# Gate weights in two fp32r parts instead of three bf16 parts, with a new step order, in an eight-core transformer kernel

## The chip, the cores and the metric

The kernel runs on the 8 cores of one Trainium2 chip. Each core works on its own two sequences, and no core waits for another. The metric is the device time of the slowest core in microseconds (us), less is better.

## What is computed

Sixteen sequences of 256 rows and 128 columns go through six stages, each of which adds its result to the rows x: ffn0, attn0, ffn0, ffn1, attn1, ffn1. Every stage begins with a layer norm. A feed-forward stage is a mixture of 8 experts of which each row takes 2. The reference of ffn0, cut to what matters here:

```python
scores = sigmoid(xf @ gate_w.T)
biased = scores + expert_bias
_, sel = top_k(biased, 2)                      # equal values: the lower index first
top_scores = take_along_axis(scores, sel)
w_t = sum(where(sel == e, top_scores, 0.0))    # one weight for each row and expert
h = square(relu((xf * w_t[:, None]) @ wu.T))
acc = acc + h @ wd.T
```

ffn1 takes a softmax over the two largest gate values, has a hidden width of 512 instead of 256 for each expert, a relu instead of its square, and biases b1 and b2. The product with b2 needs the same gate weights.

## The kernel before

One core holds two sequences, called streams 0 and 1. The text of a stage is a Python generator for each engine, and every `yield` ends a step. The order in which an engine takes the steps of stream 0 (digit 0), stream 1 (digit 1) and the steps that prepare constants (digits 2 and 3) is written out as a string of digits for each engine in `TURNS` (L84 and on). Within one digit the order never changes. An engine works strictly in this order, so a step that waits holds up all that stand behind it. Semaphores carry the dependences between engines.

A feed-forward stage goes like this. VectorE makes the row statistics (L136, L140) and the centred rows (L147, or L151 in ffn1), GpSimd the reciprocal deviation `rstd` (L159, L161). TensorE transposes the rows (L168), ScalarE copies them out (L175), TensorE multiplies with the gate (L266), ScalarE takes the exponential (L314 or L318), which needs `rstd` in ffn0. VectorE splits x into a high and a low fp32r part (L403, L404).

Then comes what this text calls **the gate chain**, a row of small VectorE instructions on 128 partitions, each of which waits for the one before through `link`. In ffn0: L420 to L425 the sigmoid, the bias and the scaling; L428 and L429 compare all 8 by 8 pairs of experts (greater, and equal); L430 masks the ties by index; L432 adds ties and greater; L433 sums to a rank; L434 keeps ranks below 2. In ffn1: L437 to L440. In both, L442 and L445 take the weight w apart into three bf16 parts, each written three times: cast, subtract, cast, subtract, cast. TensorE transposes the 72 columns of parts (L274), ScalarE copies them to `wT` (L321), and `spread_weights` (L237) multiplies a stored 72x128 selection matrix of one expert with `wT`, which adds up the parts and repeats the weight of each row over all 128 partitions. ScalarE copies that to `wb` (L304), four times in a stage, two experts each.

The experts follow in steps j, 8 in ffn0 and 16 in ffn1. `up(j)` is six fp32r matmuls (L227 to L229), VectorE scales the result with `wb` (L379 in ffn0, L384 in ffn1), ScalarE makes `h_hi` and `h` (L333, L338), the rest `h_lo` is made by VectorE (L394, L397) or GpSimd (L356), and `down(j)`, in two steps, is six matmuls (L251, L252, L257). At the end L292 transposes back and L456 adds to x. There are 8 gate chains, two for each of four feed-forward stages.

The experts' weights are split once into high and low parts: ScalarE casts (L969), VectorE subtracts for ffn0 (L976 and L978, digit 3 of its string), GpSimd for ffn1 (digit 2 of its string). Another part of the preparation, digit 2 of VectorE's string, splits the bias b2 in the same way as the weights, one pass of L1056, L1058, L1060 for each part.

The attention stages use the matmuls L517 (projection), L528 and L548 (transposes), L538, L539, L566, L567 (scores), L510 (values) and L578 to L588 (output). GpSimd masks the exponentials of attn0 in eight steps `keep` (L664, L667).

## Time and profile before

| | us |
|---|---|
| median of 3 runs | 313.53 (313.18 to 313.73) |
| the profiled execution, its own time | 312.55 |
| its span on the slowest core, from the first to the last instruction | 310.8 |
| spans of the 8 cores | 307.2 to 310.8 |
| TensorE busy / VectorE busy / ScalarE busy / GpSimd busy | 264.6 / 233.3 / 192.4 / 135.4 |

The profiled execution is 0.98 us faster than the median of the three runs, and 1.75 us of its time lie around the span. Busy time of TensorE counts pipelined matmuls, whose ends are modelled. The granted clock of TensorE is 1.0 (2.4 GHz) or 0.5 (1.2 GHz); the page gives it in tenths for 40 slices of 7.77 us. In the lists of instructions the first number is the start in us from the beginning of the span, the second the duration.

### The profile page before, as it was taken

Reading aid. Unit: us, or ns where it says so; the run is one execution under the profiler, and the core shown is the slowest. Engines: PE = TensorE matmul, PEld = TensorE weight load, DVE = VectorE, ACT = ScalarE, POOL = GpSimd, SP = SyncE. Lnnn points to the kernel's source line nnn. Section 1 sums busy time; section 2 is a strip of 40 time slices with the busy share of each in tenths; the row PEclk is TensorE's granted clock in tenths of the full one; section 3 lists DMA queues with packets and bytes.
Section 4 is the critical chain, followed back from the end, with each engine's and each line's share of the span. In section 5 each row is a group of like instructions: output and inputs, shape, how many; then the busy total and the mean of one; then the engine's idle time right before and its main releaser. Section 6 shows DMA issues by size and latency. Waiting matters only on the chain.

```text
span 310.8 us, 5990 instructions; the slowest of 8 cores (307.2 to 310.8 us)
## 1 busy us (share of the span) xinstructions
PE 264.6 (85%) x1992; PEld 224.2 (72%) x1992; DVE 233.3 (75%) x856; ACT 192.4 (62%) x387; POOL 135.4 (44%) x182
## 2 busy tenths in 40 slices
PE   0389699668989889699999999978779789999995
PEld 0369488437756569588899999946656468999995
DVE  2799975589952488787999687866998847888572
ACT  1579489633646548486768678406528627587762
POOL 1024058860689706042555986431000104638653
PEclk9999779855557589989999999975555859999999
DMA  6999920000000000000499990000000000000000
GB/s 93 286 232 333 209 37 2 0 2 0 3 0 2 0 2 1 0 3 0 57 120 117 123 127 5 2 2 0 2 1 0 2 0 3 0 3 0 3 18 19
DMA packets 15688, 14.07 MB, mean 45 GB/s; under 512 B 1504, under 2 KB 13608, under 8 KB 15656
## 3 DMA queue, kind: packets, MB, share of 16 engines
q1 hardware_dynamic: 15656, 13.68, 25.4%
q8 instruction: 16, 0.26, 0.4%
q14 instruction: 16, 0.13, 0.1%
HBM read 12.36 MB, written 1.31 MB: 44 GB/s over the span
## 4 chain that ended last, share of the span: by engine, by line
PE 58%; DVE 21%; ACT 6%; issue 5%; POOL 5%; DMA 2%; SPq 0%; DVEq 0%; POOLq 0%; ACTq 0%
PE s_banks L227 6%; PE s_banks L257 6%; PE s_banks L228 6%; PE s_banks L229 6%; PE s_banks L251 5%; PE s_banks L252 5%; PE s_banks L510 5%; DVE s_junk L726 4%; PE s_banks L566 3%; PE s_banks L517 2%; DMA ffn_up_raw<-in_up 2%; PE s_banks L237 2%; PE s_banks L528 2%; PE s_banks L538 2%; DVE s_scaled L379 2%
## 5 line engine op out<-in xcount | busy, mean ns | idle before, releaser
L356 POOL TENSOR_TENSOR s_h_lo<-s_h,s_h_hi 128x512 fp32r<-128x512 f32 x56 | 73.7, 1327 | 69.2 <-ACT s_h L338 66.7
L333 ACT ACTIVATE s_h_hi<-s_scaled 128x512 fp32r<-128x512 f32 x96 | 59.7, 631 | 20.1 <-DVE s_scaled L384 14.8
L227 PE MATMUL s_banks<-s_x_hi,ffn_up_hi 128*128 128x256 f32 x192 | 61.0, 318 | 3.6 <-DVE s_scaled L384 1.3
L384 DVE SCALAR_TENSOR_TENSOR s_scaled<-s_banks,b,s_wb 128x256 f32<-128x256 f32 x128 | 54.2, 476 | 12.5 <-PE s_banks L229 8.3
L228 PE MATMUL s_banks<-s_x_lo,ffn_up_hi 128*128 128x256 f32 x192 | 56.1, 292 | 0.0
L229 PE MATMUL s_banks<-s_x_hi,ffn_up_lo 128*128 128x256 f32 x192 | 55.7, 290 | 0.0
L251 PE MATMUL s_banks<-s_h_hi,ffn_down_hi 128*128 128x256 f32 x192 | 50.5, 285 | 0.0
L252 PE MATMUL s_banks<-s_h_hi,ffn_down_lo 128*128 128x256 f32 x192 | 49.7, 282 | 0.0
L338 ACT ACTIVATE s_h<-s_scaled 128x512 f32<-128x512 f32 x76 | 47.1, 621 | 0.0
L227 PEld LDWEIGHTS s_banks<-s_x_hi,ffn_up_hi 128*128 128x128 f32 x192 | 39.0, 203 | 7.5 <-DVE s_scaled L384 3.0
L257 PE MATMUL s_banks<-s_h_lo,ffn_down_hi 128*128 128x256 f32 x192 | 40.2, 292 | 1.2 <-DVE s_h_lo L394 0.9
L228 PEld LDWEIGHTS s_banks<-s_x_lo,ffn_up_hi 128*128 128x128 f32 x192 | 38.9, 203 | 0.1
L229 PEld LDWEIGHTS s_banks<-s_x_hi,ffn_up_lo 128*128 128x128 f32 x192 | 38.7, 202 | 0.0
L251 PEld LDWEIGHTS s_banks<-s_h_hi,ffn_down_hi 128*128 128x128 f32 x192 | 36.3, 189 | 0.0
L252 PEld LDWEIGHTS s_banks<-s_h_hi,ffn_down_lo 128*128 128x128 f32 x192 | 36.3, 189 | 0.0
L159 POOL TENSOR_TENSOR s_vare<-s_mv,first 128x2 f32<-128x2 f32 x12 | 2.6, 215 | 76.7 <-DVE s_mv L140 76.3
L257 PEld LDWEIGHTS s_banks<-s_h_lo,ffn_down_hi 128*128 128x128 f32 x192 | 29.4, 189 | 3.1 <-DVE s_h_lo L394 1.2
L566 PE MATMUL s_banks<-s_q2T,s_kT 26*128 26x256 f32 x64 | 21.2, 521 | 3.3 <-ACT s_oT L597 2.3
L379 DVE SCALAR_TENSOR_TENSOR s_scaled<-s_banks,s_wb 128x512 f32<-128x512 f32 x32 | 21.4, 681 | 3.2 <-PE s_banks L229 1.8
L304 ACT COPY s_wb<-s_banks 128x512 f32<-128x512 f32 x32 | 18.6, 582 | 6.8 <-PE s_banks L237 6.6
L726 DVE CUSTOM_DVE_ANT_0 s_junk<-s_banks,mask,s_null_s 128x128 bf16<-128x128 f32 x64 | 22.8, 412 | 0.0
L510 PE MATMUL s_banks<-s_probs,s_v 128*32 128x256 f32 (+1 forms) x256 | 22.3, 503 | 0.0
(159 smaller groups left out, 533.4 us busy)
## 6 DMA issues: line engine op xcount, KB each, us to landing
ffn_up_raw<-in_up SPq DMA_DIRECT2D x4, 512.0 KB, 9.1
ffn_down_raw<-in_down SPq DMA_DIRECT2D x4, 512.0 KB, 10.1
table_k<-curves_dram SPq DMA_DIRECT2D x16, 128.0 KB, 7.9
table_q<-curves_dram SPq DMA_DIRECT2D x16, 128.0 KB, 9.9
ffn_up_raw<-in_up SPq DMA_DIRECT2D x4, 256.0 KB, 7.3
ffn_down_raw<-in_down SPq DMA_DIRECT2D x4, 256.0 KB, 7.2
curves_dram<-s_curves SPq DMA_DIRECT2D x4, 256.0 KB, 9.1
wqkv<-in_wqkv SPq DMA_DIRECT2D x2, 192.0 KB, 3.3
```

What stands on the lines that cost most here:

```text
L227: mm(u, f.up_hi[:, k, :], m.x_hi[:, :], start=True, stop=False)
L228: mm(u, f.up_hi[:, k, :], m.x_lo[:, :], start=False, stop=False)
L229: last = mm(u, f.up_lo[:, k, :], m.x_hi[:, :], start=False, stop=True)
L251: mm(y, f.down_hi[:, k, :], h, start=k == 0, stop=False)
L252: mm(y, f.down_lo[:, k, :], h, start=False, stop=False)
L257: q = mm(y, f.down_hi[:, k, :], h, start=False, stop=last and i == 1 and f.b2 is None)
L333: nc.scalar.activation(m.h_hi[:, j % NH, :], m.scaled[:, j % NS, :], rounded).then_inc(s.hi_full, 1)
L338: nc.scalar.activation(m.h[:, j % NH, :], m.scaled[:, j % NS, :], rounded).then_inc(s.h_full, 1)
L356: nc.gpsimd.tensor_tensor(m.h_lo[:, j % NH, :], m.h[:, j % NH, :], m.h_hi[:, j % NH, :].bitcast(fp32), ALU.subtract).then_inc(s.lo_pool, 1)
L384: i = v.scalar_tensor_tensor(out=m.scaled[:, j % NS, k * T:(k + 1) * T], in0=s.ps[:, j % NU, k * T:(k + 1) * T], scalar=f.b1[:, 2 * j + k: ...
L510: i = mm(o, w.v[:, t, h, :], w.probs[:, h // 2 % NPR, h % 2, lo:hi], start=t == 0, stop=t == 1)
L726: i = v.tensor_tensor_reduce(out=w.junk[:, h % NJ, lo:hi], in0=s.ps[:, h % 4, lo:hi], in1=f.bias_q(h, t), scale=1.0, scalar=least, op0=ALU ...
```

## The change

**Parts.** The gate weight is taken apart into two fp32r parts (high: a cast; low: one subtraction) instead of three bf16 parts. They are written five times, so that 80 rows of `wT` take the place of 72. `wT`, the split b2 and the selection matrix become fp32r. b2 is split in two passes instead of three.

**Ties.** The result of `is_equal` times the index mask and the result of `is_gt` stand side by side in one tile of 16 columns for each expert, and one reduction over 16 sums both. The addition L432 goes away. `is_equal` now comes first, `is_gt` behind its wait.

**Selection matrix.** `pick` has one column for each expert instead of 128 equal ones; the matmul reads that column 128 times with step 0. The cast of 1024 columns at the start (L1068) becomes one of 8, and the cast of the bf16 identity (L1066) goes.

**Order.** All four strings are made anew. The moves that matter for the text below:

- VectorE, first stage: the split of the second chunk of ffn0's weights (two steps, L976 and L978) stands behind the first gate chain instead of ahead of stream 0's x split. ScalarE copies the transposed rows (L175) ahead of its first cast, and takes L321 three casts earlier.
- VectorE, end of the first stage: the last `h_lo` of stream 0 stands ahead of the b2 split instead of behind it and one scaling step.
- GpSimd, first two stages: several of the weight splits for ffn1 come some steps later; two of them no longer stand ahead of attn0's first steps.
- GpSimd, end of attn0: the `rstd` of stream 0's second ffn0 stage stands behind the last three steps of stream 1's attention (the null products, and the last two `keep`), of which the last waits for stream 1's last exponential; before it stood ahead of them. A weight split (L976) that stood right behind the last `keep` comes some steps later. TensorE takes stream 0's L168 and L266 one group of L510 later.
- VectorE, stream 1's second ffn0 stage: the gate chain stands ahead of the `h_lo` of stream 0's last expert but one instead of behind it, and the x split three steps earlier. TensorE takes the transpose of the parts one `down` earlier, ScalarE the exponential two steps earlier.
- VectorE, stream 0's first ffn1 stage: the gate chain comes three steps earlier; stream 1's first ffn1 chain comes four steps later. TensorE's order in the attention and ffn1 stages shifts by one or a few steps in many places.

```diff
@@ -29,8 +29,9 @@
-NPARTS = 3
-WR = NPARTS * NPARTS * E
+NPARTS = 2
+WCOPIES = 5
+WR = WCOPIES * NPARTS * E
...
     "vector": (
-        "003333003333333021103030010003033200120021011010011111101111000111000011000110000000000011011111111111111111"
-        "000000100100110000000100100101011101110111011100001100010010010100010110110000100001111010111100110110010011"
...
+        "003300333333301301320033300100330002100022101011110111110110101110001010011000000001010000011111111111111111"
+        "000000100001011000100010001001011100111011101011001010010010010000010000101011011001111001111100010110100101"
...
     "gpsimd": (
-        "010020102212100000211211121200002200000222112111101112100001110100000000120011000110011111111111000010000011"
-        "001011111111"),
+        "010002101210000021122111122000200020002211211211211100010011122001000000000110011000111111111111000010000000"
+        "111011111111"),
...
@@ -234,7 +235,7 @@
         if two:
             pe.wait_ge(s.wb_copied, c * E // 2 + two)
         for i in range(2):
-            last = mm(s.ps[:, 2, i * T:(i + 1) * T], g.pick[0:WR, 2 * two + i, :], m.wT[0:WR, :], start=True, stop=True)
+            last = mm(s.ps[:, 2, i * T:(i + 1) * T], g.pick[0:WR, 2 * two + i:2 * two + i + 1].broadcast_to([WR, P]), m.wT[0:WR, :], start=True, stop=True)
         last.then_inc(s.wb_full, 1)
 
     def down(j):
@@ -271,7 +272,7 @@
     yield
     pe.wait_ge(s.w_ready, c + 1)
     for t in range(ST):
-        i = nc.tensor.transpose(s.ps[0:WR, 1, :].bitcast(bf16)[:, 512 + t * P:512 + (t + 1) * P], m.wparts_flat[:, t, :], g.ident_bf[:, :])
+        i = nc.tensor.transpose(s.ps[0:WR, 1, T + t * P:T + (t + 1) * P].bitcast(fp32r), m.wparts_flat[:, t, :], g.ident_r[:, :])
     i.then_inc(s.wT_psum, 1)
     yield
     pe.wait_ge(s.wT_ready, c + 1)
@@ -318,7 +319,7 @@
         nc.scalar.activation(m.gexp[:, :], m.gsub[:, :], ACT.Exp).then_inc(s.gate_exp, 1)
     yield
     act.wait_ge(s.wT_psum, c + 1)
-    nc.scalar.copy(m.wT[0:WR, :], s.ps[0:WR, 1, :].bitcast(bf16)[:, 512:512 + T]).then_inc(s.wT_ready, 1)
+    nc.scalar.copy(m.wT[0:WR, :], s.ps[0:WR, 1, T:2 * T]).then_inc(s.wT_ready, 1)
     yield
     copy_weights(0)
     for j in range(f.nj):
@@ -425,11 +426,10 @@
         v.tensor_tensor(m.glog[:, :, :], m.glog[:, :, :], s.norm.rstd[:, :].unsqueeze(2).broadcast_to([P, ST, E]), ALU.mult)
         other = m.biased[:, :, :].unsqueeze(2).broadcast_to([P, ST, E, E])
         own = m.biased[:, :, :].unsqueeze(3).broadcast_to([P, ST, E, E])
-        v.tensor_tensor(m.ahead[:, :, :, :], other, own, ALU.is_gt)
-        link(v.tensor_tensor(m.tied[:, :, :, :], other, own, ALU.is_equal))
-        link(v.tensor_tensor(m.tied[:, :, :, :].rearrange("p t a b -> p t (a b)"), m.tied[:, :, :, :].rearrange("p t a b -> p t (a b)"),
-                             g.lower[:, :].unsqueeze(1).broadcast_to([P, ST, E * E]), ALU.mult))
-        link(v.tensor_tensor(m.ahead[:, :, :, :], m.ahead[:, :, :, :], m.tied[:, :, :, :], ALU.add))
+        tied = m.ahead[:, :, :, E:2 * E]
+        link(v.tensor_tensor(tied, other, own, ALU.is_equal))
+        v.tensor_tensor(m.ahead[:, :, :, 0:E], other, own, ALU.is_gt)
+        link(v.tensor_tensor(tied, tied, g.lower[:, :].rearrange("p (a b) -> p a b", b=E).unsqueeze(1).broadcast_to([P, ST, E, E]), ALU.mult))
         link(v.tensor_reduce(m.rank[:, :, :], m.ahead[:, :, :, :], AX.X, ALU.add))
         link(v.scalar_tensor_tensor(out=m.w[:, :, :], in0=m.rank[:, :, :], scalar=float(TOP_K), in1=m.glog[:, :, :],
                                     op0=ALU.is_lt, op1=ALU.mult))
@@ -438,12 +438,9 @@
         link(v.tensor_reduce(m.wsum[:, :], m.w[:, :, :], AX.X, ALU.add))
         link(v.reciprocal(m.wrec[:, :], m.wsum[:, :]))
         link(v.tensor_tensor(m.w[:, :, :], m.w[:, :, :], m.wrec[:, :].unsqueeze(2).broadcast_to([P, ST, E]), ALU.mult))
-    for a in range(NPARTS):
-        i = v.tensor_copy(m.wparts[:, :, :, a, :], m.w[:, :, :].unsqueeze(2).broadcast_to([P, ST, NPARTS, E]))
-        if a < NPARTS - 1:
-            link(i)
-            link(v.tensor_tensor(m.w[:, :, :], m.w[:, :, :], m.wparts[:, :, 0, a, :], ALU.subtract))
-    i.then_inc(s.w_ready, 1)
+    wide = m.w[:, :, :].unsqueeze(2).broadcast_to([P, ST, WCOPIES, E])
+    link(v.tensor_copy(m.wparts[:, :, :, 0, :], wide))
+    v.tensor_tensor(m.wparts[:, :, :, 1, :], wide, m.wparts[:, :, :, 0, :].bitcast(fp32), ALU.subtract).then_inc(s.w_ready, 1)
     for j in range(f.nj + 1):
         yield
         if j < f.nj:
@@ -844,8 +841,8 @@
         for name, columns in FIRST.items():
             view[name] = first[:, at:at + columns]
             at += columns
-        g = group(ident=view["ident"], ident_bf=sb("ident_bf", [P, P], bf16), ident_r=sb("ident_r", [P, P], fp32r),
-                  pick=sb("pick", [WR, E, P], bf16), lower=view["lower"],
+        g = group(ident=view["ident"], ident_r=sb("ident_r", [P, P], fp32r),
+                  pick=sb("pick", [WR, E], fp32r), lower=view["lower"],
                   neg_half=view["neg_half"], eps=view["eps"], load_tables=load_tables, curves_ready=curves_ready, curves_stored=curves_stored)
 
 
...
-                m.ahead, m.tied = fb("ahead", [P, ST, E, E], fp32, stack), fb("tied", [P, ST, E, E], fp32, stack)
+                m.ahead = fb("ahead", [P, ST, E, 2 * E], fp32, stack)
...
-                m.wparts = fb("wparts", [P, ST, NPARTS, NPARTS, E], bf16, stack)
+                m.wparts = fb("wparts", [P, ST, WCOPIES, NPARTS, E], fp32r, stack)
                 m.wparts_flat = m.wparts[:, :, :, :, :].rearrange("p t b a e -> p t (b a e)")
-                m.wT, m.wb = fb("wT", [WR, T], bf16, stack), fb("wb", [P, 2, 2 * T], fp32, stack)
+                m.wT, m.wb = fb("wT", [WR, T], fp32r, stack), fb("wb", [P, 2, 2 * T], fp32, stack)
...
@@ -1055,17 +1052,16 @@
                 for n in range(NPARTS):
                     v.tensor_copy(b2_part[:, :], b2_rows[:, :]).then_inc(b2_step, 1)
                     dve.wait_ge(b2_step, 2 * n + 1)
-                    v.scalar_tensor_tensor(out=b2_sum[:, :], in0=b2_part[:, :], scalar=part_rows[:, n:n + 1], in1=b2_sum[:, :],
+                    v.scalar_tensor_tensor(out=b2_sum[:, :], in0=b2_part[:, :].bitcast(fp32), scalar=part_rows[:, n:n + 1], in1=b2_sum[:, :],
                                            op0=ALU.mult, op1=ALU.add)
-                    v.tensor_tensor(b2_rows[:, :], b2_rows[:, :], b2_part[:, :], ALU.subtract).then_inc(b2_step, 1)
+                    v.tensor_tensor(b2_rows[:, :], b2_rows[:, :], b2_part[:, :].bitcast(fp32), ALU.subtract).then_inc(b2_step, 1)
                     dve.wait_ge(b2_step, 2 * n + 2)
                 v.tensor_copy(f1.b2[:, :], b2_sum[:, :]).then_inc(b2_ready, 1)
 
             dve.wait_ge(load_const, 16)
             v.tensor_scalar(f0.gate, f0.gate, -1.0, None, ALU.mult)
-            v.tensor_copy(g.ident_bf[:, :], g.ident[:, :])
             v.tensor_copy(g.ident_r[:, :], g.ident[:, :])
-            v.tensor_copy(g.pick[:, :, :], view["pick"][0:WR, :].unsqueeze(2).broadcast_to([WR, E, P])).then_inc(const_ready, 1)
+            v.tensor_copy(g.pick[:, :], view["pick"][0:WR, :]).then_inc(const_ready, 1)
...
```

## Rows read from the trace of the kernel before

**Rows 1.** The page: TensorE's busy tenths and clock by slice, chain by engine.

```profile
PE   0389699668989889699999999978779789999995
...
PEclk9999779855557589989999999975555859999999
...
PE 58%; DVE 21%; ACT 6%; issue 5%; POOL 5%; DMA 2%; SPq 0%; DVEq 0%; POOLq 0%; ACTq 0%
```

**Rows 2.** VectorE in order of time, 10 to 15.3 us: start, duration, instruction.

```profile
10.34 0.43 DVE L976 TENSOR_TENSOR ffn_down_lo<-ffn_down_raw,ffn_down_hi 128x256 fp32r<-128x256 f32 x1
...
11.02 0.28 DVE L403 CAST s_x_hi<-s_xT 128x256 fp32r<-128x256 f32 x1
...
13.32 0.29 DVE L432 TENSOR_TENSOR s_ahead<-s_ahead,s_tied 128x128 f32<-128x128 f32 x1
13.65 0.29 DVE L433 TENSOR_REDUCE s_rank<-s_ahead 128x16 f32<-128x128 f32 x1
...
14.18 0.19 DVE L442 CAST s_wparts<-s_w 128x48 bf16<-128x48 f32 x1
...
15.04 0.19 DVE L442 CAST s_wparts<-s_w 128x48 bf16<-128x48 f32 x1
```

**Rows 3.** VectorE's groups by line and form: count, busy us, mean ns.

```profile
L404 DVE TENSOR_TENSOR s_x_lo<-s_xT,s_x_hi 128x256 fp32r<-128x256 f32 x8 | 3.4, 425 | 0.3
...
L757 DVE TENSOR_REDUCE s_null_s<-s_null_qk 128x32 f32<-128x256 f32 x2 | 0.8, 410 | 0.0
```

**Rows 4.** TensorE in order of time: L274, idle time before it and its releaser.

```profile
15.28 0.43 PE L274 MATMUL s_banks<-ident_bf,s_wparts 128*72 128x128 bf16 x2 [1.81 <-DVE s_wparts L442]
...
33.96 0.30 PE L274 MATMUL s_banks<-ident_bf,s_wparts 128*72 128x128 bf16 x2 [2.17 <-DVE s_wparts L442]
...
112.35 0.30 PE L274 MATMUL s_banks<-ident_bf,s_wparts 128*72 128x128 bf16 x2 [0.35 <-DVE s_wparts L442]
...
129.68 0.30 PE L274 MATMUL s_banks<-ident_bf,s_wparts 128*72 128x128 bf16 x2 [2.39 <-DVE s_wparts L442]
...
145.60 0.30 PE L274 MATMUL s_banks<-ident_bf,s_wparts 128*72 128x128 bf16 x2 [0.43 <-DVE s_wparts L442]
```

**Rows 5.** VectorE in order of time, third pass of the b2 split.

```profile
36.64 0.22 DVE L1056 CAST b_part<-b_rows 72x128 bf16<-72x128 f32 x1
...
37.48 0.22 DVE L1062 CAST b_split<-b_sum 72x128 bf16<-72x128 f32 x1
```

**Rows 6.** TensorE in order of time, behind the last h_lo of stream 0.

```profile
38.96 0.79 PE L257 MATMUL s_banks<-s_h_lo,ffn_down_hi 128*128 128x256 f32 x2 [0.92 <-DVE s_h_lo L394]
```

**Rows 7.** GpSimd in order of time, end of attn0.

```profile
103.79 0.69 POOL L161 TENSOR_TENSOR s_rstd<-s_vare,first 128x2 f32<-128x2 f32 x1
...
107.39 0.76 POOL L667 TENSOR_SCALAR_AFFINE_SELECT s_probs<-s_probs 128x256 f32<-128x256 f32 x2
108.12 1.26 POOL L976 TENSOR_TENSOR ffn_down_lo<-ffn_down_raw,ffn_down_hi 128x512 fp32r<-128x512 f32 x1
```

**Rows 8.** ScalarE in order of time, exponential of the third gate chain.

```profile
107.25 0.43 ACT L314 ACTIVATE s_gexp<-s_banks,s_rstd 128x8 f32<-128x8 f32 x2
```

**Rows 9.** VectorE in order of time, third and fourth gate chain; idle in brackets.

```profile
108.20 1.21 DVE L422 TENSOR_TENSOR s_biased<-s_glog,first 128x16 f32<-128x16 f32 x1
...
122.59 0.69 DVE L394 TENSOR_TENSOR s_h_lo<-s_h,s_h_hi 128x512 fp32r<-128x512 f32 x1 [1.40 <-ACT s_h L338]
...
125.49 0.69 DVE L394 TENSOR_TENSOR s_h_lo<-s_h,s_h_hi 128x512 fp32r<-128x512 f32 x1
126.10 0.17 DVE L420 TENSOR_SCALAR s_gsub<-s_gexp 128x16 f32<-128x16 f32 x1
```

**Rows 10.** TensorE's weight loads by line and form: count, busy us, mean ns.

```profile
L228 PEld LDWEIGHTS s_banks<-s_x_lo,ffn_up_hi 128*128 128x128 f32 x192 | 38.9, 203 | 0.1
...
L237 PEld LDWEIGHTS s_banks<-s_wT,pick 72*128 72x128 bf16 x64 | 4.5, 105 | 4.8 <-ACT s_wb L304 2.3 <-ACT s_wT L321 1.3
```

**Rows 11.** The chain that ended last: four matmuls in a row, start, duration.

```profile
289.71 0.47 PE s_banks L257 x4
```

More of the change, by code:

```diff
@@ L93 @@
-        "111111111111110111100000000001000100011111001101111101111100100000100000010000100001010010101010011001111111"
-        "1101111111111111"),
+        "022022020222000100100000030003301310111311111011101131101000010331111111000000000000000000100110111111111011"
+        "111111001000010000100001000001101110111101111010111000100000010000000010000001000101110111111011100110001110"
+        "111111111111110111100000000000100100011110100111111101111100100000100000001001000001010001010010111100111111"
@@ L104 @@
+        "110111010111000111011110001000000000000100010000000000001000000010010000010110001011011111111101111011111110"
+        "111111100001111100110011111001111111110000110001000111001101000100010011011110011111111100011110111001111001"
+        "110010010100100000001000000000010001000010000010010010010010100101010011001111011101110101110111111011111111"
         "11111111111111111"),
@@ L863, in ffn_layer @@
                          loaded=[sem(f"load_{name}_{n}") for n in range(2 * E * nb // (2 * nb))], chunk=2 * nb, **own)
-        f1 = ffn_layer(1, 4, 2, ctx, other_lo={}, gate=sb("gate1", [P, E]), b1=sb("b1", [P, 4 * E]), b2=sb("b2_split", [WR, D], bf16), scale=0.5 / E)
+        f1 = ffn_layer(1, 4, 2, ctx, other_lo={}, gate=sb("gate1", [P, E]), b1=sb("b1", [P, 4 * E]), b2=sb("b2_split", [WR, D], fp32r), scale=0.5 / E)
         mask = sb("mask", [P, T])
@@ L880, in program @@
         part_rows = sb("part_rows", [WR, NPARTS])
-        b2_rows, b2_part, b2_sum = sb("b2_rows", [WR, D]), sb("b2_part", [WR, D], bf16), sb("b2_sum", [WR, D])
+        b2_rows, b2_part, b2_sum = sb("b2_rows", [WR, D]), sb("b2_part", [WR, D], fp32r), sb("b2_sum", [WR, D])
         def stream(number):
```

16 lines of the change are left out of this document (6 added, 10 removed).

## The prediction

> **What bounds the kernel now.** I read the page first. The chain that ended last runs 58% of its length through TensorE and 21% through VectorE, 5% through GpSimd and 5% through issue [rows 1]. So a cheaper VectorE helps only where TensorE waits for it. The line of TensorE by slice tells where that can be: counted from 0, it stands at 9 in slices 17 to 25 (132 to 202 us) and 33 to 38 (256 to 303 us), which hold the long ffn1 stretches, and mostly at less before and between [rows 1]. In the ffn1 stretches four matmuls follow each other in 0.47 us, 0.117 us each [rows 11]; nothing that VectorE saves there comes out at the end. The line of the granted clock shows 5 (1.2 GHz) through the first attention stage (slices 8 to 11) and the second (27 to 30), and 7 in slices 4 and 5, behind stretches in which TensorE idled [rows 1].
>
> Then I looked for the gate chains, because the change is in them, and read what TensorE was doing when each ended. Of eight, five end in a wait of TensorE for VectorE: 1.81, 2.17, 0.35, 2.39 and 0.43 us ahead of L274 [rows 4]. These waits, not the busy time of the chain, are what can be won. The other three fall where TensorE has other work and count for nothing.
>
> **The shorter chain.** Behind the last rank step stand cast, subtract, cast, subtract, cast. From the start of the first cast to that of the third pass 15.04 - 14.18 = 0.86 us, and the third lasts 0.19: 1.05 us [rows 2]. After the change one cast and one subtraction are left, both of 80 elements for each partition. No row shows a cast to 80 fp32r columns; the nearest are 48 columns at 0.19 and 256 at 0.28 [rows 2], I take 0.21, near the first. The subtraction lies between 128 elements at 0.29 and 256 at 0.425 [rows 2, 3], 1.05 ns an element; going down by 48 elements gives 0.24. With 0.02 between them the tail is 0.47 us: **0.58 us** less. In ffn0 L432 and its wait go, 13.65 - 13.32 = 0.33 us [rows 2], while the reduction grows from 128 elements to 256, 0.29 to 0.41 us [rows 2, 3]; that leaves **0.20 us**. A chain of ffn0 is thus 0.78 us shorter, one of ffn1 0.58. The bounds for the two new forms, 0.1 us either way on each chain, are 0.4 us for the sum. L432 also read two tiles of SBUF, and such an instruction can be held up: L422, 16 elements wide, took 1.21 us in the third chain, just while GpSimd's split L976 ran from 108.12 to 109.38 [rows 7, 9]; none of these stalls is in the sum but the one below.
>
> **First stage, 9 to 40 us.** VectorE is the bound here; I count only two idle gaps of some size on it, and TensorE is idle ahead of the two chains [rows 4]. Its work falls by 0.78 for each of two chains. The third pass of the b2 split goes: 37.48 - 36.64 = 0.84 us [rows 5]. Sum **2.4 us**. The move of two split steps behind the first chain brings that chain forward by 11.02 - 10.34 = 0.68 us [rows 2], but the work is only put later on the same full engine, so I count it at zero, with 0.7 us as the upper end. The casts left out at the start run before the weights have arrived: zero. The move of `h_lo` ahead of the b2 split ends a wait of TensorE of 0.92 us for it [rows 6]: **0.9 us**, between 0 (stream 1's scaling, now behind the split, is late instead) and 0.92. GpSimd's splits that move back free attn0's first steps; they are paid for later while that engine waits, and I count nothing.
>
> **Third chain, end of attn0.** Two things meet. The chain is 0.78 us shorter, and L976 no longer stands where it held up L422, another 1.0 us (1.21 less the 0.17 of its like, L420) [rows 9]. But the new order puts stream 0's `rstd` on GpSimd behind stream 1's last `keep`, which ends at 108.15. With its first instruction and 0.69 us [rows 7] it is there at about 109.1, and the exponential, which began at 107.25 [rows 8], waits for it: 1.85 us later. 1.85 - 1.0 - 0.78 is +0.1 us, and TensorE had waited only 0.35 us there [rows 4]. Behind the waiting exponential ScalarE's queue holds stream 1's output copy, which stream 1's end needs. Net **0**, between 1.9 us lost and 0.35 won.
>
> **Fourth chain.** VectorE began it at 126.10, behind an `h_lo` at 125.49 (0.61) [rows 9], and that behind x's split, 0.28 + 0.425 = 0.71 by its quiet instances [rows 2, 3]. Now the chain stands ahead of that `h_lo`, and x's split three steps earlier, where VectorE had 1.40 us idle ahead of another `h_lo` at 122.59 [rows 9]. So it can begin at 126.10 - 0.61 - 0.71 = 124.8 and end at 124.8 + (129.68 - 126.10) - 0.78 = 127.6; TensorE fell idle at 129.68 - 2.39 = 127.3 [rows 4]. The delayed `h_lo` now makes one `down` wait for some 0.6 us. **1.8 us**, between 0.8 (the chain alone) and 2.4 (the whole wait).
>
> **Fifth chain.** **0.4 us**, the wait of 0.43 [rows 4]; the 0.58 and the earlier place cover it, and behind it TensorE is full.
>
> **The selection matmuls.** There are 64, and 8 pairs of transposes beside them. They become fp32r over 80 rows. The columns that stream through stay 256, at the spacing of the fp32r matmuls around them [rows 11]. The load of the stationary side was 105 ns; other loads of 128 f32 columns take 203 [rows 10], and with step 0 no row shows one. Those 203 ns loads run beside matmuls spaced 0.117 us, with 0.1 us of idle before 192 of them [rows 10, 11]; so I take 0, with 0.1 us each as the far bound. The row speaks first; beside it stands the Trainium skill, "TensorE: Matmul & The Clock Gate", section "The mechanism" of part 3, which says that a load overlaps running matmuls only where the row group differs. By that rule the longer load would come out at the end, 64 times; this trace, with 128-row loads under 128-row matmuls, does not agree. It is the slow rival below.
>
> **Sum.** 2.4 + 0.9 + 0 + 1.8 + 0.4 = 5.5 us. Against the profiled execution that is 312.55 - 5.5 = 307.05; the median of the runs shown is 0.98 us higher, so 313.53 - 5.5 = **308.0 us**.
>
> **The rivals.**
> *Given back in the attention stages and in the new order.* Savings ahead of 60 us have to pass the attention stage at clock 0.5, where both streams share all engines and every order has changed by a step or more. If the late `rstd` costs its full 1.9 us and `h_lo` wins nothing (0.9) and the fourth chain only its 0.8, the sum is 2.4 - 1.9 + 0.8 + 0.4 = 1.7, near 311.8. For it: the GpSimd rows. Against: TensorE has work waiting there.
> *The clock.* Where TensorE's idle ahead of the second and fourth chain shrinks, the low clock that follows it (7 in slices 4 and 5, 8 in slice 17 [rows 1]) may not come. 0.3 and 0.3 of two slices and 0.2 of one, of 7.77 us each, are 6.2 us of clock lost; if half of that lies on the path, 3.1 us more: 304.9.
> *No change.* The chains are shorter but TensorE waits for something else each time, such as the weights' low parts: 313.5.
> *Slower: the fp32r selection matmul.* If each load is exposed at 0.2 us instead of hidden, 64 cost 12.8 us; about half of the pairs lie in stretches where TensorE is full, 6.5 us: 308.0 + 6.5 = 314.5. It turns the sign from 5.5 / 32 = 0.17 us on each of those.
>
> **How the numbers follow.** Forecast 0.55; given back 0.20; clock 0.13; no change 0.05; slower 0.07. A measurement of this kernel tells about 0.2%, 0.6 us, from no change. Faster: 0.55 + 0.20 + 0.13 = 0.88; same 0.05; slower 0.07. The range runs from the clock case to a little beyond the given-back case: 304.8 to 312.2.
>
> **What would show it.** Right: L274's waits near 15, 34 and 130 us shrink together by over 3 us; the tail of the chain lasts 0.47 us; two b2 passes; L237 spaced 0.12 us. Wrong: L237's loads with idle between the pairs; the exponential of the third chain waiting for `rstd` beyond 2 us with TensorE idle; a longer attention stage; more slices at 5.

## The result, and the profile of the changed kernel

| | before | changed |
|---|---|---|
| median (us) | 313.36 (4 runs) | 310.09 (309.42 to 321.76, 4 runs) |
| ratio to before, 95% interval | | 0.9897 [0.9865, 0.9928] |
| the same kernel, measured again | 313.72 (17 runs) | 309.82 (4 runs), 0.9885 [0.986, 0.991] |
| profiled execution, its own time | 312.55 | 309.73 |

The kernel became 3.3 to 3.9 us faster; 5.5 were forecast. A kernel on 8 cores sometimes runs in a slower state, in which TensorE is granted a lower clock; ratios are of executions in the faster state alone, medians and ranges of all, so where the two disagree the ratio is what counts.

The page of the changed kernel, lines that answer to [rows 1]:

```profile
span 307.9 us, 5958 instructions; the slowest of 8 cores (304.0 to 307.9 us)
...
PE   0599678876999999889999999969879798999995
...
PEclk9999799675555569999999999965556759999999
...
PE 64%; DVE 18%; ACT 9%; issue 5%; DMA 1%; POOL 1%; SPq 0%; DVEq 0%; ACTq 0%; POOLq 0%
```

The 8 in slice 17 of the clock line is gone, slices 4 and 5 (7 and 7 before) are 7 and 9, and slice 7 is a 6 for an 8. VectorE's share of the chain fell from 21% to 18%, TensorE's rose from 58% to 64%.

The first gate chain on VectorE, in order of time, answers to [rows 2]:

```profile
9.80 0.17 DVE L421 TENSOR_SCALAR s_gsub<-s_gexp 128x16 f32<-128x16 f32 x1
...
11.12 0.29 DVE L432 TENSOR_TENSOR s_ahead<-s_ahead,first 128x128 f32<-128x128 f32 x1
11.44 0.42 DVE L433 TENSOR_REDUCE s_rank<-s_ahead 128x16 f32<-128x256 f32 x1
11.89 0.18 DVE L434 SCALAR_TENSOR_TENSOR s_w<-s_rank,s_glog 128x16 f32<-128x16 f32 x1
12.10 0.20 DVE L442 CAST s_wparts<-s_w 128x80 fp32r<-128x80 f32 x1
12.34 0.24 DVE L443 TENSOR_TENSOR s_wparts<-s_w,s_wparts 128x80 fp32r<-128x80 f32 x1
```

The tail lasts 12.58 - 12.10 = 0.48 us instead of 1.05. The whole chain runs from 9.80 to 12.58, 2.78 us; in the trace of before it took from 11.68 to 15.23, 3.55. That is 0.77 less.

TensorE in order of time, the five transposes that answer to [rows 4] and the row that answers to [rows 6]:

```profile
12.64 0.44 PE L275 MATMUL s_banks<-ident_r,s_wparts 128*80 128x128 f32 x2 [1.05 <-DVE s_wparts L443]
...
32.92 0.32 PE L275 MATMUL s_banks<-ident_r,s_wparts 128*80 128x128 f32 x2 [2.23 <-DVE s_wparts L443]
33.52 0.50 PE L258 MATMUL s_banks<-s_h_lo,ffn_down_hi 128*128 128x256 f32 x2 [0.28 <-DVE s_h_lo L395]
...
40.60 0.39 PE L228 MATMUL s_banks<-s_x_hi,ffn_up_hi 128*128 128x256 f32 x1 [0.88 <-DVE s_scaled L380]
...
111.64 0.56 PE L275 MATMUL s_banks<-ident_r,s_wparts 128*80 128x128 f32 x2
...
128.51 0.32 PE L275 MATMUL s_banks<-ident_r,s_wparts 128*80 128x128 f32 x2 [0.96 <-DVE s_wparts L443]
...
141.54 0.28 PE L275 MATMUL s_banks<-ident_r,s_wparts 128*80 128x128 f32 x2
...
271.06 0.32 PE L275 MATMUL s_banks<-ident_r,s_wparts 128*80 128x128 f32 x2 [0.68 <-DVE s_wparts L443]
```

The five waits are 1.05, 2.23, none, 0.96, none: 4.24 us instead of 7.15. The second did not shrink at all. A new one of 0.68 us stands ahead of the eighth transpose, in the last ffn1 stage, where the kernel before has none. The wait of 0.92 for the last `h_lo` is gone, but further on TensorE waits 0.88 us for a scaling of stream 1. On VectorE, in order of time, that is this row:

```profile
39.86 1.28 DVE L380 SCALAR_TENSOR_TENSOR s_scaled<-s_banks,s_wb 128x512 f32<-128x512 f32 x2
```

Directly ahead of it stand row statistics (L137, L141) and an `h_lo`. The b2 split had ended at 36.42 us, and VectorE was idle for 0.64 us since then, so the split is not what this scaling waited for.

To see where time is won and lost, the next table gives when stream 1 leaves each stage (end of its update of x, L456 and L808 of before), as a mean over the 8 cores, and, summed from 7 us on and also as a mean of the cores, TensorE's idle time and the time at the granted clock of 0.5. The last two rows are experiments told below.

| us | ffn0 | attn0 | ffn0 | ffn1 | attn1 | ffn1 | idle | clock 0.5 |
|---|---|---|---|---|---|---|---|---|
| before | 55.8 | 114.8 | 149.8 | 203.9 | 261.6 | 307.1 | 35.3 | 100.7 |
| changed | 54.1 | 116.9 | 148.3 | 199.9 | 257.1 | 303.2 | 33.1 | 93.9 |
| new parts, order of before | 53.4 | 113.1 | 147.0 | 201.2 | 258.0 | 303.2 | 33.5 | 92.6 |
| old parts, new order | 55.9 | 118.4 | 151.7 | 204.7 | 261.7 | 308.3 | 37.2 | 94.7 |

The changed kernel wins 1.7 us in the first stage, loses 3.8 in attn0, and has all of it and more back by the end of the first ffn1.

### The profile page after: what moved, and what is told of

It is laid out like the page before. It is cut to its first block, busy times and chain, and to the rows that moved or that the text cites. A ratio compares the mean times of both kernels' runs of the same rounds, so it can differ in the third digit from the quotient of the medians.

```text
span 307.9 us, 5958 instructions; the slowest of 8 cores (304.0 to 307.9 us)
## 1 busy us (share of the span) xinstructions
PE 266.5 (87%) x1992; PEld 227.5 (74%) x1992; DVE 228.9 (74%) x824; ACT 192.7 (63%) x387; POOL 134.6 (44%) x182
## 4 chain that ended last, share of the span: by engine, by line
PE 64%; DVE 18%; ACT 9%; issue 5%; DMA 1%; POOL 1%; SPq 0%; DVEq 0%; ACTq 0%; POOLq 0%
PE s_banks L228 7%; PE s_banks L258 6%; PE s_banks L252 6%; PE s_banks L230 6%; PE s_banks L229 6%; PE s_banks L507 6%; PE s_banks L253 6%; DVE s_junk L723 5%; PE s_banks L563 3%; PE s_banks L514 3%; PE s_banks L238 3%; PE s_banks L525 2%; ACT s_probs L643 2%; PE s_banks L169 2%; PE s_banks L575 2%
## 5 line engine op out<-in xcount | busy, mean ns | idle before, releaser
L228 PE MATMUL s_banks<-s_x_hi,ffn_up_hi 128*128 128x256 f32 x192 | 58.3, 304 | 3.0 <-DVE s_scaled L380 1.6
L229 PE MATMUL s_banks<-s_x_lo,ffn_up_hi 128*128 128x256 f32 x192 | 55.8, 291 | 0.0
L228 PEld LDWEIGHTS s_banks<-s_x_hi,ffn_up_hi 128*128 128x128 f32 x192 | 38.3, 200 | 5.7 <-DVE s_scaled L380 2.3
L258 PE MATMUL s_banks<-s_h_lo,ffn_down_hi 128*128 128x256 f32 x192 | 39.2, 288 | 0.9 <-DVE s_h_lo L395 0.9
```

Of the source, the lines that this page charges most:

```text
L228: mm(u, f.up_hi[:, k, :], m.x_hi[:, :], start=True, stop=False)
L229: mm(u, f.up_hi[:, k, :], m.x_lo[:, :], start=False, stop=False)
L258: q = mm(y, f.down_hi[:, k, :], h, start=False, stop=last and i == 1 and f.b2 is None)
```

## The experiments

Each was compared with the kernel before on the same chip (medians of before 313.69 to 313.96). To compare two experiments I subtract their ratios and multiply by 313.8 us; with intervals of about 0.003 either way such a difference is known to some 1.2 us. The stage times are each of one execution; they say where, the ratios say how much.

**The two halves of the change.** All four strings of `TURNS` are exchanged, nothing else; once in the changed kernel, once in the kernel before.

```diff
     "vector": (
-        "003300333333301301320033300100330002100022101011110111110110101110001010011000000001010000011111111111111111"
+        "003333003333333021103030010003033200120021011010011111101111000111000011000110000000000011011111111111111111"
...
```

> The changed kernel with the four step strings of the kernel before: only the arithmetic of the change. Measured by now: the whole change takes 310.09 us where before takes 313.36, and the means over the eight cores say that stream 0's first attention stage grew from 60.7 us to about 65. Theory 'order': the new order costs about 3.3 us there and wins elsewhere; then this kernel keeps the first attention stage at 60 to 61.5 us for stream 0 and lands at 309 to 310.5 us (ratio about 0.988 to 0.991: 2.4 us from the first stage, 0.8 to 2 at the fourth chain). Rival 'clock': the longer stage comes from where TensorE's low granted clock falls once everything ahead starts earlier, whatever the order; then it grows to 63 us or more here too and the gain is under 1.5 us (ratio 0.995 or above).

Measured: 309.03 us (307.57 to 315.71, 6 runs), ratio 0.9842 [0.9813, 0.9872].

> The kernel before with the four new step strings: only the order. Theory 'order': about 3.3 us lost in the first attention stage, about as much won by the h_lo ahead of the b2 split, by the fourth chain's place and in the first ffn1 stage; 312 to 314 us (ratio 0.996 to 1.003), with stream 0's first attention stage at 64 us or more. Rival 'clock': that stage stays near 61 us, because nothing ahead of it is much earlier, and the total falls by more than 2 us (ratio under 0.993).

Measured: 314.92 us (313.78 to 316.89, 12 runs), ratio 1.0043 [1.0021, 1.0065].

So the new parts alone are worth 0.0158, 5.0 us, and the new order gives some of that back: 0.0043, 1.3 us, both with the old parts (give or take 0.7) and with the new (0.9885 against 0.9842, give or take 1.2). The stage table shows where stream 1 gains and loses. With the order of before the new parts leave attn0's length as it was (59.0 and 59.7 us for stream 1, from ffn0's end to attn0's); with the new order it is 62.5 with the old parts and 62.8 with the new. From stream 1's exit from attn0 to the end the new order then needs less: 186.3 us against 190.1 with the new parts, 189.9 against 192.3 with the old.

The transposes in `new_parts_old_order`, TensorE in order of time, and the clock line of its page:

```profile
11.18 0.44 PE L275 MATMUL s_banks<-ident_r,s_wparts 128*80 128x128 f32 x2 [1.04 <-DVE s_wparts L443]
...
31.45 0.32 PE L275 MATMUL s_banks<-ident_r,s_wparts 128*80 128x128 f32 x2 [1.37 <-DVE s_wparts L443]
...
127.19 0.32 PE L275 MATMUL s_banks<-ident_r,s_wparts 128*80 128x128 f32 x2 [1.66 <-DVE s_wparts L443]
```

```profile
PEclk9999999555575659989999999987555959999999
```

Here the second wait falls from 2.17 to 1.37, as the shorter chain makes one expect, and slices 4 to 6 are all 9: no core has any time at 0.5 ahead of attn0. In the changed kernel the second wait is 2.23 us in the mean of the cores, and every core goes to 0.5 between 32 and 40 us. The first instruction of the second chain on VectorE shows why, first with the order of before, then in the changed kernel:

```profile
28.61 0.16 DVE L421 TENSOR_SCALAR s_gsub<-s_gexp 128x16 f32<-128x16 f32 x1
```

```profile
30.15 0.10 DVE L421 TENSOR_SCALAR s_gsub<-s_gexp 128x16 f32<-128x16 f32 x1
```

TensorE fell idle at 31.45 - 1.37 = 30.08 and at 32.92 - 2.23 = 30.69 us. In the order of before the chain starts 1.5 us ahead of that, in the new order 0.5, on all cores (1.46 and 0.54 in the mean). The new order thus makes this wait 0.8 us longer (3.04 in `old_parts_new_order`, mean of the cores, against 2.23 before), and the shorter chain only takes that back.

**attn0 alone in the old order.** The changed kernel, with the strings of before from TensorE's step 78 to 172 and the matching steps of the other engines.

```diff
     "tensor": (
-        "000000000010020001000000010000000001010011011111111111110011111111111111101000100000010011100100001100011010"
+        "000000000010020001000000010000000001010011011111111111110011111111111111101000000010001001100010100001100011"
...
```

> The changed kernel, but with the steps of the first attention stage (about 58 to 112 us) on TensorE, VectorE, ScalarE and GpSimd in the order of the kernel before; the rest of the new order stays. Theory 'order': the stage falls back to about 61 us for stream 0 and the total to 306 to 308 us (ratio 0.978 to 0.984), faster than both kernels. Rival 'clock': no more than 0.7 us faster than the change as a whole (ratio 0.987 or above).

Measured: 310.16 us (309.78 to 312.07, 6 runs), ratio 0.9901 [0.9871, 0.9931]. Stream 0 leaves attn0 at 101.0 us (mean of the cores), between the 98.8 of `new_parts_old_order` and the 103.0 to 103.4 of the changed kernel. So of the 4.4 us that the new order costs stream 0 up to there, about half comes from steps that lie ahead of attn0 proper and half from those within. Stream 1 gained nothing: its projection (the second run of L514) began 1.6 us later than in the old order (58.5 against 56.9 us), and it left attn0 at 117.3. The time did not follow.

> The changed kernel once more, on this chip and with more rounds, so that the three others can be set against it. Both theories: ratio 0.9865 to 0.9928, as measured before, 309.5 to 310.5 us.

Measured: 309.82 us (309.63 to 310.37, 4 runs), ratio 0.9885 [0.986, 0.991].

**Where the order may change.** The old order up to a point and the new behind it, and the mirror. The first two kernels change over where TensorE is about to leave stream 0's attn0 (its step 172); the third some 15 steps later, where stream 1 has left it too.

```diff
     "vector": (
-        "003300333333301301320033300100330002100022101011110111110110101110001010011000000001010000011111111111111111"
+        "003333003333333021103030010003033200120021011010011111101111000111000011000110000000000011011111111111111111"
         "000000100001011000100010001001011100111011101011001010010010010000010000101011011001111001111100010110100101"
...
```

> The changed arithmetic, with the order of before up to the end of the first attention stage on all four engines, and the new order behind it. Theory A, the two halves of the order are worth something each by themselves: the first half of the old order brings stream 1 out of attention at 113.1 us (mean of the cores in new_parts_old_order), the second half of the new one needed 186.3 us from there to the end of the last stage (change_again and the profile after: 116.9 to 303.2), against 190.1 in the old order. Together 299.4 instead of 303.2, a time of about 305.5 us, ratio 0.974. Theory B, what stream 1 gains in attention is only work that TensorE has then not yet done for the other stream, and it is paid back behind: within 1 us of new_parts_old_order, 308.5 to 310, ratio 0.984 to 0.989.

Measured: 308.57 us (308.06 to 310.82, 6 runs), ratio 0.9854 [0.9823, 0.9884]. Its strings differ from those of `attn0_old_order` only in the first stage (TensorE's steps 9 to 59 and the matching ones of the other engines). The difference, 0.0047, is 1.5 us, give or take 1.3. That is as much as the whole new order costs, so its loss lies, as far as this can tell, in the first stage.

> The mirror of it: the changed arithmetic, the new order up to the end of the first attention stage, the order of before behind it. Theory A: 116.9 us at the end of stream 1's attention and 190.1 from there, 307.0, a time of about 313 us, ratio 0.998. Theory B: 309 to 310.5 us, ratio 0.985 to 0.99, as every other mixture.

Measured: 315.75 us (313.41 to 324.22, 12 runs), ratio 1.005 [1.0026, 1.0073].

> The changed arithmetic, the order of before up to where stream 1 has left attn0 as well (on TensorE and VectorE up to the row statistics and the transpose of its second ffn0, GpSimd up to its last keep), the new order behind it. In old_to_attn0_new_behind stream 1 left attn0 at 116.0 us (mean of the cores) against 113.1 in the old order, because the last copy and the output matmuls of stream 1 already came in the new order. Read over all runs so far, the new back half ends 186.3 to 186.6 us after stream 1 leaves attn0, the old one 190 to 192. Theory A, that this time is a property of the back half and stream 1 is what it waits for: 113.3 + 186.5 = 299.8, a time of about 305.8 us, ratio 0.975, the fastest so far. Theory B, the back half is TensorE-bound over both streams together, so that stream 1's lead is paid back: 308 to 309.5 us, ratio 0.983 to 0.987.

Measured: 309.32 us (308.13 to 309.46, 5 runs), ratio 0.9848 [0.9825, 0.9871].

Theory A fell in the third run. Stream 1 left attn0 at 113.7 us as planned, and the new back half then took 190.0 us, not 186.5. The fourth wait for the gate chain was down to 0.19 us there (mean of the cores; 1.60 in the old order) and the stage of stream 1 still lasted 34.3 us (33.9). I read the lead in attn0 and the short back half as two sides of one thing: what stream 1 is let through earlier, TensorE still has to do for the other stream. No run tests this by itself. Theory B isn't whole either, since not every mixture is equal. With the old front half both back halves give 0.984 to 0.985; with the new front half the new back gives 0.989 and the old one 1.005. The new back half repairs what the new front half breaks, and no more. Nothing here beat `new_parts_old_order` clearly; it and the two mixtures with an old front are the fastest kernels of the study.

**What a chain is worth.** In the order of before, the tail of each chain is made twice.

```diff
     link(v.tensor_copy(m.wparts[:, :, :, 0, :], wide))
+    link(v.tensor_tensor(m.wparts[:, :, :, 1, :], wide, m.wparts[:, :, :, 0, :].bitcast(fp32), ALU.subtract))
+    link(v.tensor_copy(m.wparts[:, :, :, 0, :], wide))
     v.tensor_tensor(m.wparts[:, :, :, 1, :], wide, m.wparts[:, :, :, 0, :].bitcast(fp32), ALU.subtract).then_inc(s.w_ready, 1)
```

> The changed arithmetic in the order of before, with cast and subtraction of the gate weight made twice, one behind the other, so that each of the 8 chains is about 0.48 us longer. If a chain is worth its length where TensorE waits for it (in new_parts_old_order ahead of the transposes near 11, 31 and 127 us) and nothing elsewhere: about 1.4 us slower than new_parts_old_order, 310.4, with the first stage 0.9 to 1.0 us longer. If VectorE is the bound of the first stage and TensorE takes up none of it later the same 1.4 comes out. If the chains were covered everywhere: 309.0 again. If every one of 8 counts: 312.9.

Measured: 312.97 us (311.55 to 315.03, 12 runs), ratio 0.9982 [0.9961, 1.0003]. VectorE in order of time, first chain:

```profile
14.98 0.20 DVE L442 CAST s_wparts<-s_w 128x80 fp32r<-128x80 f32 x1
15.22 0.24 DVE L443 TENSOR_TENSOR s_wparts<-s_w,s_wparts 128x80 fp32r<-128x80 f32 x1
15.49 0.20 DVE L444 CAST s_wparts<-s_w 128x80 fp32r<-128x80 f32 x1
15.73 0.24 DVE L445 TENSOR_TENSOR s_wparts<-s_w,s_wparts 128x80 fp32r<-128x80 f32 x1
```

A chain is 15.49 - 14.98 = 0.51 us longer, eight are 4.1 us, and 0.0140 is 4.4 us, give or take 1.2. That is more than the 1.5 of the three chains in front of which TensorE waited, and more than the 2.6 of five. It doesn't show that each of the eight counts. Stream 1 leaves the six stages 2.2, 2.3, 3.3, 3.3, 4.1 and 4.3 us later. The first ffn1, with two chains, adds nothing; the last ffn1, with two more, adds 0.2; attn1, which has none, adds 0.8. Part of the 2.2 is not the edit: the first weights reached this run's cores 1.6 us later (ScalarE's first cast at 8.71 us, mean, against 7.09). Counted from ScalarE's seventh cast, the last one ahead of its copy of the first chain's parts, the first stage is 1.1 us longer, which is the length of its two chains.

Two things moved that could make up the rest. TensorE's five waits grew by 2.0 us together (mean of the cores). And its time at clock 0.5, from 7 us on, grew from 92.6 to 97.4 us: five of eight cores go to 0.5 ahead of attn0, where none did. How much of the 4.4 is the waits and how much the clock stays open.

**The ties.**

```diff
         tied = m.ahead[:, :, :, E:2 * E]
-        link(v.tensor_tensor(tied, other, own, ALU.is_equal))
         v.tensor_tensor(m.ahead[:, :, :, 0:E], other, own, ALU.is_gt)
+        link(v.tensor_tensor(tied, other, own, ALU.is_equal))
...
-        link(v.tensor_reduce(m.rank[:, :, :], m.ahead[:, :, :, :], AX.X, ALU.add))
+        link(v.tensor_tensor(m.ahead[:, :, :, 0:E], m.ahead[:, :, :, 0:E], tied, ALU.add))
+        link(v.tensor_reduce(m.rank[:, :, :], m.ahead[:, :, :, 0:E], AX.X, ALU.add))
```

> The changed arithmetic in the order of before, but the ties are added to the greater ones by an instruction of 128 elements again and the reduction is over 128. The prediction gave 0.20 us to a chain of ffn0, of which there are four. chain_tail_doubled lengthened 8 chains by 0.48 us and cost 4.4 us, about its whole sum and more. If the time follows the length of every chain: 4 x 0.20 = 0.8 us slower than new_parts_old_order, 309.8. If only the chains count that end in a wait of TensorE (three of the four, none in ffn1): 0.6, 309.6. If it is lost in other waits: 309.0.

Measured: 310.46 us (309.9 to 311.32, 6 runs), ratio 0.9894 [0.9873, 0.9915]: 1.6 us slower than `new_parts_old_order`, about 0.4 to 2.8. The 0.8 of four chains lies within; zero does not. A chain of ffn0 is 0.19 us longer (2.97 for 2.78), and counted from the seventh cast the first stage, with two of them, 0.4. Five of the eight cores go to clock 0.5 ahead of attn0.

**The b2 split.**

```diff
-                for n in range(NPARTS):
+                for n in range(NPARTS + 1):
...
-                    v.scalar_tensor_tensor(out=b2_sum[:, :], in0=b2_part[:, :].bitcast(fp32), scalar=part_rows[:, n:n + 1], in1=b2_sum[:, :],
+                    v.scalar_tensor_tensor(out=b2_sum[:, :], in0=b2_part[:, :].bitcast(fp32), scalar=part_rows[:, min(n, 1):min(n, 1) + 1], in1=b2_sum[:, :],
```

> The changed arithmetic in the order of before, with a third pass of the b2 split added again (cast, multiply-add and subtraction of 80x128). The prediction put 0.84 us of the first stage down to this pass, since VectorE was taken to be the bound there. If so, the first stage ends 0.8 us later than in new_parts_old_order (38.0 and 53.4 us for the two streams) and the kernel is about 0.8 us slower, 309.8. If the pass lay beside a wait for TensorE, nothing moves, 309.0.

Measured: 310.46 us (310.22 to 324.66, 6 runs), ratio 0.9898 [0.9877, 0.992]: 1.8 us slower, about 0.6 to 2.9. From the seventh weight cast on the first stage is 1.0 us longer. The pass counts in full, and three of its eight cores go to clock 0.5 again ahead of 42 us.

**The late rstd.** The changed kernel; at the end of attn0 TensorE and ScalarE go back to the old order. On GpSimd I exchanged the stretch of the string just behind the one that holds `rstd`.

```diff
     "gpsimd": (
-        "010002101210000021122111122000200020002211211211211100010011122001000000000110011000111111111111000010000000"
+        "010002101210000021122111122000200020002211211211211102100001112001000000000110011000111111111111000010000000"
...
```

> The change as it is, but at the end of attn0 GpSimd, TensorE and ScalarE take a handful of steps in the order of before: stream 0's rstd ahead of stream 1's last keeps, and its transpose and gate matmul one group of value matmuls earlier. If that late rstd were what held the third gate chain, its exponential (mean of the cores 107.2 us) comes 1.5 us earlier and stream 0's second ffn0 ends near 129.3 instead of 130.8 us; 1 us of it at the end, 309.0. By the prediction's net zero for this step, 310.0 within 0.3. If the trace of after is right that the exponential waited for the gate matmul and not for rstd, the gain comes only with the matmul's move, which is part of this edit too.

Measured: 313.22 us (310.61 to 314.79, 12 runs), ratio 0.9973 [0.9948, 0.9998], 2.8 us slower than the changed kernel. The expectation describes another kernel than ran: `rstd` stayed behind the last `keep`, and its users came early. One more thing changed: on GpSimd a weight split (L973) now follows `rstd` at once. ScalarE, then TensorE, in order of time:

```profile
107.04 0.42 ACT L315 ACTIVATE s_gexp<-s_banks,s_rstd 128x8 f32<-128x8 f32 x2 [2.01 <-POOL s_rstd L162]
```

```profile
110.88 0.32 PE L275 MATMUL s_banks<-ident_r,s_wparts 128*80 128x128 f32 x2 [1.72 <-DVE s_wparts L443]
```

The exponential waits 2.01 us for `rstd`, and TensorE then waits 1.72 for the chain (1.52 in the mean of the cores). Not all of the 1.72 is `rstd`: the chain's first instruction took 0.71 us instead of 0.17, while that split ran on GpSimd (106.91 to 108.18). VectorE:

```profile
107.50 0.71 DVE L421 TENSOR_SCALAR s_gsub<-s_gexp 128x16 f32<-128x16 f32 x1 [2.77 <-ACT s_gexp L315]
```

In the changed kernel, ScalarE in order of time, it waits for the gate matmul:

```profile
108.15 0.42 ACT L315 ACTIVATE s_gexp<-s_banks,s_rstd 128x8 f32<-128x8 f32 x2 [1.11 <-PE s_banks L267]
```

There TensorE has one group of value matmuls ahead of that matmul, and no wait ahead of its transpose (the row at 111.64 above). With the users early, the late `rstd` holds up the chain; with TensorE's move beside it that is hidden. What it costs at the end is less clear. The profiled execution, 310.61 us, is the fastest of the twelve and only 0.9 slower than that of the changed kernel, so the trace doesn't show the 2.8. Over all its executions about half of it is a longer span of the mean core, and the rest a wider scatter of the cores.

**The rows of the selection matmul.**

```diff
-WCOPIES = 5
+WCOPIES = 2
```

> The changed arithmetic in the order of before, but the two parts of the gate weight are written twice instead of five times, so that the selection matmuls and transposes run over 32 rows instead of 80. Cast and subtraction fall from 80 to 32 elements, about 0.05 us each, 0.1 us on each of 8 chains. If the rows cost nothing beside that: 0.2 to 0.8 us faster than new_parts_old_order, 308.2 to 308.8. If TensorE's clock follows how many rows a matmul uses, the granted clock of this run is lower in the ffn stages and the time longer, 310 or more. If neither: 309.0.

Measured: 320.93 us (317.18 to 338.64, 7 runs), ratio 1.0152 [1.0113, 1.0192], 9.7 us slower than `new_parts_old_order`. No theory had this. The clock is not the cause: the time at 0.5 over the whole span is 90.8 us, against 93.8. It is seen where four lines of TensorE in the full stretch of ffn1 are laid beside each other. In `two_copies`:

```profile
188.81 0.40 PE L258 MATMUL s_banks<-s_h_lo,ffn_down_hi 128*128 128x256 f32 x2
189.15 0.50 PE L238 MATMUL s_banks<-s_wT,pick 32*128 32x256 f32 x2
189.57 0.39 PE L228 MATMUL s_banks<-s_x_hi,ffn_up_hi 128*128 128x256 f32 x1
189.80 0.28 PE L229 MATMUL s_banks<-s_x_lo,ffn_up_hi 128*128 128x256 f32 x1
```

In the changed kernel, with 80 rows:

```profile
182.35 0.40 PE L258 MATMUL s_banks<-s_h_lo,ffn_down_hi 128*128 128x256 f32 x2
182.58 0.40 PE L238 MATMUL s_banks<-s_wT,pick 80*128 80x256 f32 x2
182.82 0.28 PE L228 MATMUL s_banks<-s_x_hi,ffn_up_hi 128*128 128x256 f32 x1
182.94 0.28 PE L229 MATMUL s_banks<-s_x_lo,ffn_up_hi 128*128 128x256 f32 x1
```

From the first to the last of these starts it is 0.59 us with 80 rows and 0.99 with 32. Over the pairs of all cores behind 170 us, the matmul ahead of a pair starts 0.117 us before it with 80 rows and 0.21 with 32; within the pair it is 0.12 and 0.22, behind it 0.118 and 0.204. Over five intervals the median is 0.593 us with 80 rows, 0.592 in the kernel before with 72 bf16 rows, and 0.977 with 32. 0.38 us for each of 32 pairs is 12.3; 9.7 came out at the end.

## Why the prediction was partly right

**Total.** 308.0 was forecast, 310.09 and 309.82 were measured. The sign and the range held. The sum of 5.5 us was made of about 3.6 for the arithmetic and 1.9 for moves; the arithmetic turned out at 5.0 and the order at -1.3. Two errors of opposite sign, 1.4 and 3.2 us, thus met in the total; that it came within 2 us is partly luck.

**The shorter chain** was right: 0.77 us measured for 0.78, the tail 0.48 for 0.47, the subtraction of 80 elements 0.24, the cast 0.20 for 0.21, the reduction 0.42 for 0.41. Where its worth ends was wrong: five chains were to count, and "the other three fall where TensorE has other work and count for nothing". `chain_tail_doubled` cost 4.4 us, more than the 2.6 of five, though its stages don't give a share to each chain, and the clock is in it too. In `new_parts_old_order` the last two stages, for which the forecast had nothing, bring 1.2 us of the 3.9 at the end of its stage table.

**First stage.** The 2.4 us for two chains and the b2 pass are what the order of before shows: stream 1 ends at 53.4 instead of 55.8, stream 0 at 38.0 instead of 40.3, with the first weights arriving at the same time (7.09 and 7.02 us). `b2_third_pass` agrees. The 0.9 us for the move of `h_lo` failed. It ended the wait of 0.92 us [rows 6], and one of 0.88 for a scaling of stream 1 came up: its lower bound, 0, but not by the reason named, since between the b2 split and that scaling VectorE was idle for 0.64 us. The order lost 0.8 us at the second chain besides, which no term held. With the rest of the new order stream 1 even ends 0.7 us later than in the old one (54.1 against 53.4), stream 0 0.3 earlier (37.7 against 38.0).

**Third chain.** Net 0 came out: the transposes are at 110.7 us (mean of the cores) for 110.8 before. The path was another. The forecast had the exponential wait for `rstd`; on seven of eight cores it waited for L267, which had been moved behind value matmuls. It began 1.5 us later (mean of the cores), for 1.85 in the forecast. The 1.0 us for the stall is right: L423, the line that was L422, took 0.17 to 0.18 us on every core, and 1.2 in `new_parts_old_order`. `rstd_ahead_of_keep` shows the exponential waiting for `rstd` where TensorE's move is missing.

**Fourth chain.** 1.8 us were forecast; the wait fell by 2.39 - 0.96 = 1.43, near the value and within its bounds. The shorter chain alone brought 0.73 of it (1.66 in `new_parts_old_order`). **Fifth chain:** 0.43 to none, as forecast. Neither is seen at the end as such, since `old_to_117_new_behind` cut the fourth wait to 0.19 and was no faster.

**Selection matmuls.** 0 was right: 0.593 us over five intervals for 0.592. The groups by line and form of the changed kernel answer to [rows 10]:

```profile
L238 PE MATMUL s_banks<-s_wT,pick 80*128 80x256 f32 x64 | 15.5, 327 | 2.0 <-ACT s_wb L305 1.5 <-ACT s_wT L322 0.5
L238 PEld LDWEIGHTS s_banks<-s_wT,pick 80*128 80x128 f32 x64 | 11.1, 215 | 3.2 <-ACT s_wb L305 2.5 <-ACT s_wT L322 0.7
```

The load with step 0 takes 215 ns in the mean, 190 in the median, twice the 105 of before, and lies hidden. The slow rival thus did not happen, but it was nearer than its 0.07 said: 0.17 us on each matmul was to turn the sign, and with 32 rows each costs 0.19. The Trainium skill, "TensorE: Matmul & The Clock Gate", section "The mechanism" of part 3, lets a load overlap only where the row group differs; loads of 80 and 128 rows under 128-row matmuls at 0.117 us do not agree. The same page, section "Why this matters for your kernels", gives a single matmul with 32 rows the same time as one with 128. That is said of one alone, which no run here shows; in a row with 128-row matmuls the distance from start to start was 0.21 us with 32 rows and 0.117 with 80.

**The step that failed** is the one that put the new order at +1.9 us through three moves (`h_lo`, the stall, the fourth chain's place) and counted the rest of the new queues at nothing. It came out at -1.3. Setting the first stage alone back to the old order is worth 1.5 us, give or take 1.3; setting attn0 alone back is worth nothing. What the first stage's new order shows is the second chain starting 1 us later against TensorE's work, a wait of 2.23 us for 1.37, and all cores at clock 0.5 behind it, where none were. Which of its moves does this, and how the cost splits between wait and clock, isn't settled.

The rival "given back in the attention stages and in the new order" named the order; its price was made of `rstd` and `h_lo`. Stream 1's attn0 is indeed 3 us longer in the new order, but that is not the loss at the end. It is 62.3 us long in `old_to_attn0_new_behind`, which is as fast as `new_parts_old_order` with 59.7.

**The clock** was half right. TensorE's time at 0.5 fell from 100.7 to 93.9 us. The stretch at 0.5 that all cores had near 130 us is gone, as the rival had it. The one of slices 4 and 5 stays, and the second wait beside it stayed at 2.23. In `new_parts_old_order` it is gone on all cores, which may be why the arithmetic alone brought 5.0 us for the 3.6 of the sum. How much of either gain this made can't be taken apart here, as the same chains end the waits and the low clock.

**What would show it.** The tail, the two passes and the spacing were as said. "Near 15, 34, 130 us shrink together by over 3 us" missed: 6.37 to 4.24 is 2.1. "A longer attention stage" was on the list of what would show it wrong, and it came.

## What to carry to other kernels

Cost a change and a new order of queues apart, and measure them apart: here the arithmetic brought 1.6% and the order took 0.4% back. The new back half cost nothing behind the old front half and was needed behind the new one. A wait removed ahead of one instruction is a promise, not a gain; read the end of each stage for both streams, and ask whether the engine behind it was short of work or merely served the other stream first. Adding up TensorE's waits can give too little for a serial chain that feeds it: here 0.51 us more on each of eight chains cost 4.4 us, while the waits grew by 2.0, and the time at the low clock grew beside them. And count stage times from an event that the edit can't move: the first weights arrived at 5 to 10 us, other on each core and in each execution.

## What was unexpected of the hardware

A matmul of 32 rows between matmuls of 128 rows starts 0.21 us behind the one ahead and holds the next back to 0.204, where 80 rows give 0.117 and 0.118; the load itself is no longer (183 ns in the median for 190). Writing the parts five times instead of twice makes a chain 0.07 us longer (2.78 for 2.71) and the kernel 9.7 us faster. Where between 32 and 72 rows this turns wasn't tried.

The clock ahead of attn0 went with the second gate wait (means of the cores). At 1.27 us in `two_copies`, and at 1.37 and 1.41 in `new_parts_old_order` and the two mixtures with an old front, no core went to 0.5 there. At 1.40 in `b2_third_pass` three of eight did, at 1.62 in `ties_added_up_again` and at 1.90 in `chain_tail_doubled` five, and at 2.23 all did, in the kernel before and in the changed one. The wait alone doesn't decide it: in `b2_third_pass` a core with 1.37 went to 0.5, and one with 1.50 did not.
